# Decoder layer with three sub-layers: implied waits left out, four buffers for gated products, another split of the last expert products, new step order

### Which function is being tuned?

```python
x = _layernorm(x + _L0_attn_ref(x, L0_attn_Wq, L0_attn_Wk, L0_attn_Wv), axis=-1)
x = _layernorm(x + _L0_xattn_ref(x, ctx_1024, ctx_1024, ...), axis=-1)
x = _layernorm(x + _L0_ffn_ref(x, L0_ffn_W_A, L0_ffn_W_B, L0_ffn_W_up, L0_ffn_W_down), axis=-1)
...
# attention: softmax(q k^T) * 1/sqrt(128) @ v, one head
...
# cross attention: 8 heads of 16, gates from q, k, v; cs = cumsum(log_sigmoid(fg))
log_D = log_fg_mat + ig[..., None, :]
max_log_D = jnp.max(log_D, axis=-1, keepdims=True)
D = jnp.exp(log_D - max_log_D)
C = qk * D
normalizer = jnp.maximum(jnp.abs(C.sum(-1, keepdims=True)), jnp.exp(-max_log_D))
h = jnp.einsum('bhst,bhtd->bhsd', C / (normalizer + EPS), vh)
...
# experts: E = 8, K = 2, R = 64, F = 256
gate_hidden = jnp.einsum('nh,erh->ner', x, W_A)
scores = jnp.sqrt(jnp.sum(gate_hidden * gate_hidden, axis=-1))
topk_scores, topk_idx = jax.lax.top_k(scores, K)
topk_w = jax.nn.softmax(topk_scores, axis=-1)
g = jnp.einsum('ner,efr->nef', gate_hidden, W_B)
up = jnp.einsum('nh,efh->nef', x, W_up)
y = jnp.einsum('nef,ehf->neh', jax.nn.silu(g) * up, W_down)
out = jnp.einsum('neh,ne->nh', y, w_full)
```

### Which lines change?

Four things are changed together.

- Waits that other waits of the same kernel imply are left out, about 580 of them as executed, on ScalarE, VectorE, GpSimd and TensorE. A few remain with the first step of a group alone.
- The gated products `hid` of the blocks have four buffers instead of two, and no wait of their own for the `down` two blocks before.
- In the last unit, the second product of each expert was GpSimd's (ScalarE copied its input out of PSUM first). Now that holds for experts 0 to 2 alone; experts 3 to 7 have both products on VectorE, straight from PSUM. The last norm's small tiles have two buffers.
- The strings of letters of all engines are new.

```diff
 ORDER = {
-    "T": "apaaaapppppapappjpppppppppajqajmaaamamujaumqamumumqumauajqaauauaqqmjmamjmuahumqhumuhaqmjhuamuaahuaum"
...
+    "T": "apaaaapppppapapappjppppppppajqajmaaamamjuaumqamumumqumuaaqjauauaqjaqmjmamamuuqhmauhjumaqhumujhqamahua"
...
-    "G": "vcccavkkkjkankkvjknknaknkjvnkknankkkjvwnksnssssanskksvsjknnkaknjkvnknknakwkssssjsnsnsksssksvsanfkkff"
-         "fjknfnffffkfnwsssssnssnsefffffffffffffewfefefefffefffefefff",
...
+    "G": "vcccavkkkjkanvkkjknknakkjnkvknnankkkjvwknssnsssasnkkssjkvnnakkjnkvknnknawkkssjsvsnksnsskssssasnkkfff"
+         "jnkfnffffkffnwsssssnsnssefffffffeffwfffffeffffffffffff",
...
+    SHARED = 3
...
-        tanh, silu2, hid = ([hidden_rows[:, 2 * t + i, :] for i in range(2)] for t in range(3))
+        tanh, silu2 = ([hidden_rows[:, 2 * t + i, :] for i in range(2)] for t in range(2))
+        hid = [hidden_rows[:, 4 + i, :] for i in range(4)]
...
-        bn6c = sb("bn6c", [S, G, 6])
-        mv3 = sb("mv3", [S, G, 2])
+        bn6c = [sb(f"bn6c{i}", [S, G, 6]) for i in range(2)]
+        mv3 = [sb(f"mv3{i}", [S, G, 2]) for i in range(2)]
...
-                    "e": [(("all " + part, e, f), "T" + ("A" if part == "gate" or f else "") +
-                           ("G" if part == "up" and f else "V")) for e in range(E) for f in range(FB)
+                    "e": [(("all " + part, e, f), "T" + ("AV" if part == "gate" else "AG" if f and e < SHARED else "V")) for e in range(E) for f in range(FB)
...
                 elif step[0] == "rstd3":
                     g = FIRST[u] + step[1]
-                    if g:
-                        pool.wait_ge(*nmr3_out(g - 1))
+                    b = g % 2
                     pool.wait_ge(*mv3_out(g))
-                    pool.tensor_tensor(negmean3[:], mv3[:, :, 0], minusone[:, 0:G], ALU.mult).then_inc(negmean3_out.sem, 1)
-                    rstd(g, mv3, var3, rstd3, mv3_out, var3_out, rstd3_out, y_ready)
+                    if g >= 2:
+                        pool.wait_ge(*nmr3_out(g - 2))
+                        pool.wait_ge(*y_ready(g - 2))
...
                         pe.wait_ge(*maxrows1_out(g))
-                        pe.wait_ge(*gated(g, "arow"))
...
-                        pe.wait_ge(*cmat_out(2 * before + 1))
                         pe.wait_ge(*u_out(2 * before + 1))
...
-                        ins = pe.matmul(psT[:, 0:128], hid[n % 2][:, f * S:(f + 1) * S],
+                        ins = pe.matmul(psT[:, 0:128], hid[n % 4][:, f * S:(f + 1) * S],
...
                     act.wait_ge(*gu_ps(n))
-                    if n >= 2:
-                        act.wait_ge(*silu_out(n - 2))
                     act.activation(tanh[n % 2], psG[n % 2][:, 0:F], ACT.Tanh, scale=0.5).then_inc(tanh_out.sem, 1)
...
-                    if i >= 2:
-                        dve.wait_ge(*u_ps(i - 2))
+                    if i >= 2 and i % 2 == 0:
+                        dve.wait_ge(*u_ps(i - 1))
...
                     dve.wait_ge(*silu_out(n))
-                    if n >= 2:
-                        dve.wait_ge(*y_ps(n - 2))
-                    dve.tensor_tensor(hid[n % 2], silu2[n % 2], psG[n % 2][:, F:2 * F], ALU.mult)\
+
+                    dve.tensor_tensor(hid[n % 4], silu2[n % 2], psG[n % 2][:, F:2 * F], ALU.mult)\
```

More of the change, by code:

```diff
@@ L49 @@
-    "S": "lcllllbbbblxxxlbbxbbybbxbbybbxbbybbbbybbbbybbbyxxxbbxbbybbxbbybfbxbfbybbxbbybbxbbybbbbybbbbyxxbbbyxb"
-         "bxbbybbxbbybbxbbfybfbbbyfbbbyyfff",
+    "T": "apaaaapppppapapppjppppppppajqajmaaamamjuaumqamumumqumuaaqjauauaqjaqmjmamamuuqhmauhjumaqhumujhqamahua"
+         "umqamjmuamuaquhumqhmahjmuahuqmajahuauaqjrmmmamuauqhumuhqmhaumjhuamqajahuaumaxmamuaumgjqghmuahjumdqhg"
+         "umgujahqdmxahudmugmqdmgaumduaqgduahuxmqghdamgdhamghjmdghduxugdagjrqdgajaaumdugmdgxqadgdumgudamgdhqgx"
+         "madughaugdjmgdhqdmduhuamqjxhugugjqdgdmxgmdgmdgmdgduhxumgqdghdgmduhugdmqxghdgmdghdgdgxurdgdguqdgdgxud"
+         "ugdgdgdxgdgdgdhdgxegdeggdedhgdedexhggedgdgxhdgdgdedexgghdgdegedodgxgedgdgeedgdgxedgdgodgdgxedgdgdgde"
+         "deoeeeoeeeoeeeoeeeeeoeo",
@@ new lines @@
+    "A": "aaaaapappppppppppppajajmaamaaumuammumunmumuaajuaunajamamammuuhmauhumjhnumjuahamahuunmamamuamuuhunmhm"
+         "ahmujuhamjaahuunammamamuwuhumunhmhaumjhuamjaahuunmaamxamuumgghmuahumjhnumujdghgdamxahudmunmgdmgaumud"
+         "gduahuxmahgdamgdnhmghmdghduxugdagjdgajaaumudngmdgxwdgdumgudamadhggxmaudghungdmgdhdmduhuamjxuhgugnjdg"
+         "dmxgmdgmdgmdgduhxugmdghdgmdufhudgnmxgfhdgmdghdgdgxudgdgudgdgxudungdwgdgdxgdgdgdhdgxegdggdedhgdedexhg"
+         "gdgdgxhdgdgdedexgghdgdegdwdgxgedfdggeedfdggxdgdgfdgdgxedgdgdgddeeeeeeefeff",
@@ new lines @@
+    "V": "pvappppaiaiavjjjqvaqaqqaqqanqqjnjnjavqanqanqaqqhjqjnjqhhqnahnqvqanqqnanqahqnjqhjhjqhrnrqanqavwnqqaqn"
+         "aqhhwqjnjqjhhanqvaqnanqqagghjqqjnhqhjgqnhgvnqqggnqqnagqahgqgnhahgaghrgjrjjqqgngngwgqqngagnwqqggaghag"
+         "ngqqahnqjqhjggnhgfqfgngqgngfffqgqgjhfgffffqgqghnhgghrggrggqqgngwngwgnggngggegeggehgehggegfgfhgfgfeff"
+         "gghrggewfweogfgeffggefffggffggoeggegggeeoeeefofeefeoefeefoeeeeefoeffffof",
+    "G": "vcccavkkkjkanvkkjknknakkjnkvknnankkkjvwknssnsssasnkkssjkvnnakkjnkvknnknawkkssjsvsnksnsskssssasnkkfff"
+         "jnkfnffffkffnwsssssnsnssefffffffeffwfffffeffffffffffff",
@@ L51 @@
+    "S": "lcllllbbbblxxxlbbxbbybbxbbybbxbbybbbbybbbbybbxyxbxbbxbbybbxbbybfbxbfbybbxbbybbxbbybbbbybbxxbbybbbyxb"
+         "bxbbybbxbbybbxbbfybbfbbyfbbbyyfff",
 }
@@ L343, in decoder_kernel @@
         all_w = sb("all_w", [S, G, E])
-        bn6c = sb("bn6c", [S, G, 6])
-        mv3 = sb("mv3", [S, G, 2])
[L346 to L349, removed]
+        bn6c = [sb(f"bn6c{i}", [S, G, 6]) for i in range(2)]
+        mv3 = [sb(f"mv3{i}", [S, G, 2]) for i in range(2)]
+        var3 = [sb(f"var3{i}", [S, G]) for i in range(2)]
+        rstd3 = [sb(f"rstd3{i}", [S, G]) for i in range(2)]
+        negmean3 = [sb(f"negmean3{i}", [S, G]) for i in range(2)]
+        nmr3 = [sb(f"nmr3{i}", [S, G]) for i in range(2)]
         qkv_loaded = sem("qkv_loaded")
@@ L672, in routing_constants, with rstd @@
                                        channel_multiplier=-1, compare_op=ALU.is_ge, fill=0.0).then_inc(route_ready, 1)
-            def rstd(i, mv, var, out_, mv_stage, var_stage, out_stage, readers):
+            def rstd(i, mv, var, out_, mv_stage, var_stage, out_stage):
                 pool.wait_ge(*mv_stage(i))
-                if i:
-                    pool.wait_ge(*readers(i - 1))
                 pool.tensor_tensor(var[:], mv[:, :, 1], epsilon[:, 0:G], ALU.add).then_inc(var_stage.sem, 1)
@@ L691, in ab @@
                 elif step == "rstd1":
-                    rstd(g, mv1, var1, rstd1, mv1_out, var1_out, rstd1_out, x1_out)
+                    rstd(g, mv1, var1, rstd1, mv1_out, var1_out, rstd1_out)
                 elif step == "spread":
@@ L696, in ab @@
                         pool.wait_ge(rows_ready, 1)
-                    if g >= 2:
-                        pool.wait_ge(*mb_ps((g - 1) * HALVES - 1))
                     pool.tensor_tensor(decay_w[p][:], arow2[:].bitcast(F32).unsqueeze(1).to_broadcast([4 * GH, G, S]),
@@ L705, in ab @@
                     i = g * G + step[1]
-                    pool.wait_ge(*x1T_sb(g))
+                    if step[1] == 0:
+                        pool.wait_ge(*x1T_sb(g))
                     if i >= 2:
@@ L715, in ab @@
                     pool.wait_ge(*hvar_out(i))
-                    if i >= 2:
-                        pool.wait_ge(*hn_out(i - 2))
                     pool.tensor_tensor(hrstd[:, heads], hvar[:, heads], minushalf[:, 0:2 * H], ALU.pow)\
@@ L722, in ab @@
                         pool.wait_ge(outw_ready, 1)
-                    else:
-                        pool.wait_ge(*hn_out(i - 1))
                     pool.tensor_tensor(hscale[:].rearrange("p (b h) d -> p b h d", b=2),
@@ L730, in ab @@
                     pool.wait_ge(*mv2_out(2 * g + 1))
-                    if g:
-                        pool.wait_ge(*x2_out(g - 1))
                     pool.tensor_tensor(var2[:], mv2[:, :, 1], epsilon[:, 0:G], ALU.add).then_inc(var2_out.sem, 1)
@@ L772, in c @@
                     g = FIRST[u] + step[1]
-                    if g:
-                        pool.wait_ge(*nmr3_out(g - 1))
+                    b = g % 2
                     pool.wait_ge(*mv3_out(g))
-                    pool.tensor_tensor(negmean3[:], mv3[:, :, 0], minusone[:, 0:G], ALU.mult).then_inc(negmean3_out.sem, 1)
-                    rstd(g, mv3, var3, rstd3, mv3_out, var3_out, rstd3_out, y_ready)
+                    if g >= 2:
+                        pool.wait_ge(*nmr3_out(g - 2))
+                        pool.wait_ge(*y_ready(g - 2))
+                    pool.tensor_tensor(negmean3[b][:], mv3[b][:, :, 0], minusone[:, 0:G], ALU.mult).then_inc(negmean3_out.sem, 1)
+                    pool.tensor_tensor(var3[b][:], mv3[b][:, :, 1], epsilon[:, 0:G], ALU.add).then_inc(var3_out.sem, 1)
+                    pool.wait_ge(*var3_out(g))
```

(76 more changed lines are left out.)

4 lines of the change are left out of this document (removed).

### What does the profiler show before the change?

How to read it: one execution, slowest core, us unless ns; L and a number is a source line. 1 busy time by engine, 2 the same in 40 slices (tenths; PEclk the granted TensorE clock), 3 DMA queues, 4 the chain that set the end, 5 groups by cost and what they waited for, 6 DMA issues and landing times. The chain is left out here.

```text
span 493.8 us, 9063 instructions
## 1 busy us (share of the span) xinstructions
PE 400.6 (81%) x2682; PEld 281.7 (57%) x2706; DVE 357.4 (72%) x1076; ACT 244.1 (49%) x600; POOL 292.0 (59%) x319
## 2 busy tenths in 40 slices
PE   6858869887868879999869987998969889799840
PEld 4735435453434545567748655867857667586530
DVE  1744797798787887988897769988844478875860
ACT  2565464754644655665455635665523533653222
POOL 7241554566398863553588897744582477515771
PEclk9997997999878979999999997999987989899985
DMA  8980101001033012223544542756856757461111
GB/s 196 293 247 1 44 0 44 2 1 44 1 118 106 29 55 65 82 80 124 196 162 145 207 126 96 236 188 228 293 182 228 230 173 261 164 215 33 49 42 43
DMA packets 61361, 62.10 MB, mean 126 GB/s; under 512 B 6640, under 2 KB 49152, under 8 KB 61312
## 3 DMA queue, kind: packets, MB, share of 16 engines
q1 hardware_dynamic: 57728, 54.17, 33.0%
q0 software_dynamic: 3584, 7.35, 5.1%
HBM read 16.34 MB, written 14.88 MB: 63 GB/s over the span
## 5 line engine op out<-in xcount | busy, mean ns | idle before, releaser
L1021 PE MATMUL psG<-xsT,expert_w 128*128 128x128 f32 x616 | 85.9, 287 | 1.0 <-DMA expert_w<-wts 1.0
L1021 PEld LDWEIGHTS psG<-xsT,expert_w 128*128 128x128 f32 x616 | 79.7, 202 | 7.1 <-issue 4.0
L1036 PE MATMUL psT<-expert_w,hidden_rows 128*128 128x128 f32 x308 | 52.8, 296 | 16.4 <-DVE hidden_rows L1618 14.6
L1036 PEld LDWEIGHTS psT<-expert_w,hidden_rows 128*128 128x128 f32 x308 | 43.7, 200 | 38.5 <-DVE hidden_rows L1618 27.6
L709 POOL TENSOR_TENSOR qmask<-x1T,headmask 128x512 f32<-128x512 f32 x32 | 33.7, 1061 | 41.7 <-PE psB L942 29.4
L1145 ACT ACTIVATE decay<-psM 128x512 f32<-128x512 f32 x64 | 38.4, 600 | 36.0 <-PE psM L924 31.8
L718 POOL TENSOR_TENSOR hrstd<-hvar,minushalf 128x16 f32<-128x16 f32 x16 | 46.5, 2907 | 14.8 <-DVE hvar L1381 14.8
L924 PE MATMUL psM<-decay_x,decay_w 128*128 128x512 f32 x64 | 40.8, 638 | 15.0 <-issue 5.8
L1203 ACT ACTIVATE hidden_rows<-psG 128x256 f32<-128x256 f32 x77 | 29.5, 384 | 43.8 <-PE psG L1021 43.2
L1613 DVE SCALAR_TENSOR_TENSOR hidden_rows<-hidden_rows,psG 128x256 f32<-128x256 f32 x77 | 31.9, 414 | 17.6 <-ACT hidden_rows L1203 16.9
L1361 DVE SCALAR_TENSOR_TENSOR cmat<-psB,decay 128x512 f32<-128x512 f32 x52 | 34.5, 685 | 13.5 <-PE psB L942 7.4
(11 more groups left out here) (272 smaller groups left out, 931.2 us busy)
## 6 DMA issues: line engine op xcount, KB each, us to landing
expert_w<-wts SPq DMA_DIRECT2D x77, 384.0 KB, 2.7
chunk_rows<-xs_d SPq DMA_DIRECT2D x17, 256.0 KB
ys_d<-chunk_rows SPq DMA_DIRECT2D x17, 256.0 KB
xs_d<-zeros SPq DMA_DIRECT2D x14, 256.0 KB, 3.9
xin<-in_x SPq DMA_DIRECT2D x8, 256.0 KB, 3.2
cin<-in_ctx SPq DMA_DIRECT2D x8, 256.0 KB, 3.5
out<-y_out SPq DMA_DIRECT2D x8, 256.0 KB, 2.5
chunk_rows<-in_L_ffn_W_down SPq DMA_DIRECT2D x1, 1024.0 KB, 6.9
```

The costliest lines, as they stand in the source:

```text
L1021: ins = pe.matmul(psG[n % 2][:, c0:c0 + S], expert_w[n % AHEAD][:, s * F + f * 128:s * F + (f + 1) * 128], xsT[j % 2][:, i, :], start=True ...
L1036: ins = pe.matmul(psT[:, 0:128], hid[n % 2][:, f * S:(f + 1) * S], expert_w[n % AHEAD][:, 2 * F + f * D:2 * F + (f + 1) * D], start=(f == ...
```

### How fast was the old version?

| | |
|---|---|
| median of 3 runs | 496.12 us |
| the profiled execution | 495.58 us, span 493.8 us |
| mean granted TensorE clock | 0.926 |
| PE busy | 400.6 us (81%) |
| DVE busy | 357.4 us (72%), 1076 instructions |
| ACT busy | 244.1 us (49%) |
| POOL busy | 292.0 us (59%) |

### Did it help?

Slower: a run takes 0.71% more time than it did.

| | before | changed |
|---|---|---|
| median | 498.58 us (22 runs) | 501.78 us (22 runs) |
| lowest and highest | 492.9, 502.18 us | 497.14, 511.14 us |
| ratio | 1 | 1.0071, 95% interval 1.004 to 1.0101 |

A later series on one chip gave 503.42 us (6 runs) against 496.34 us (29 runs), ratio 1.017 (1.0112 to 1.0227). Both intervals lie above 1, so the cost is real; they do not touch each other, so its size is not settled between 0.7% and 1.7%. Some executions are disturbed, with a lower granted clock and a longer time: the medians count them, the ratios leave them out, and the first profiled execution of the changed kernel was one (511.14 us, clock 0.900). It is the shortest of that series' six, so it shows the smaller part of the cost.

A forecast was written before the change was run, and what follows sets the result against it. Up to about 470 us, hand-over chains between TensorE, ScalarE and VectorE were taken as the bound. Gains of 0.5 + 1 + 2.3 + 1.5 + 0.7 = 6.0 us took 496.1 to 490.1 us, range 483.5 to 496.0.

The forecast's parts named there:

- the step that failed most: The changed sequence of steps on all engines: most shift only a few places, allowed 0.7 us of gain as a guess.
- Waits and product buffers: Some 580 satisfied waits left out over four engines, 1 us; third and fourth product buffer in the blocks, 0.5 us.
- the norm's second buffer: Last norm: two buffers remove the variance's 1.48 us stall for the output of the group before, gain 1.5 us.
- The new split of the last products: Last expert products on VectorE at 0.69 us, not GpSimd at 1.27 us; ScalarE's copy falls away; gain 2.3 us.
- Two stalls of TensorE: Before the last down matmuls, 2.36 and 1.31 us: 3.67 us less two products of 0.69 us gives 2.3 us.
- The way to the other side: TensorE meets hand-overs 0.5 us later at some twenty places, giving 500 us; chance of slower 0.09.

### Why was the prediction wrong?

The change was forecast to make the kernel 6 us faster (490.1 us, range 483.5 to 496.0), and it is 0.7% slower: 501.78 against 498.58 us in 22 runs each. Part of the forecast gain was there; the step that failed most is the one that priced the new order at a gain of 0.7 us, as a guess. With the same waits, buffers and split, the old order took 493.58 us and the new one 503.42 us on one chip: a cost of 9.8 us. In the 22 runs the whole change cost less than in that series (ratio 1.0071 against 1.017), so the sizes below are those of that chip.

**The main cause is one letter of the new order,** that is, the place of one step in ScalarE's fixed list. On ScalarE the output of group 5's last norm stands ahead of the last tanh of the last unit. The output waits for a factor that GpSimd makes only behind its last gather, so the tanh, whose matmul had ended at 471.0 us, ran at 475.8 us; VectorE stood 5.07 us, TensorE 5.89 us, and the 16 down matmuls of the last expert then took 3.62 us, at a granted clock of 0.53. From the last gather to the end the changed kernel took 24.4 us, the kernel before 19.5 us. With that one output put behind the tanh, and nothing else, the changed kernel fell from 503.42 to 496.62 us on the same chip, ratio to before 1.017 (1.0112 to 1.0227) and 1.0011 (0.9973 to 1.0049), its last stretch to 19.9 us, and those matmuls to 2.02 us. The other way round, the letter put ahead of the tanh in the old order raised the last stretch from 19.5 to 25.4 us and the median from 493.58 to 496.67 us, though on another chip; the ratios to before are 0.9951 (0.9916 to 0.9987) and 1.0019 (0.9976 to 1.0062). By the two pairs of traces the letter costs 4.5 and 5.9 us of that stretch. The Trainium skill, "PSUM — Partial Sum Buffer", section "Engine vs sequencer instructions", calls the queues of ScalarE, VectorE and GpSimd strict FIFO. By that rule, the trace agrees: a tanh of 0.57 us whose input was ready stood behind an output of 1.65 us that was not.

**The rest of the new order seems to cost some 3 us more.** Without the bad letter it still took 496.62 us, against 493.58 us for the old order with the same few waits and the same split; the intervals of their ratios overlap a little (1.0011 (0.9973 to 1.0049) and 0.9951 (0.9916 to 0.9987)). The traces can't place it: the last gather ended at 473.1 and 472.5 us in the new order and at 470.5 us in the old one, but at 473.7 us in another trace of that same old body, where only the end of ScalarE's list differs. No run took the body's order apart; what in it costs time stays open.

**Waits and product buffers, forecast at 1 + 0.5 us, and the norm's second buffer, at 1.5 us: about right.** With these alone in the old order and the old split, the kernel took 492.79 us for 496.34, ratio 0.9956 (0.9915 to 0.9996), which is 2.2 us with 0.2 and 4.2 us as bounds, for 3.0 forecast. The norm's part shows in the trace: the 1.48 us that the variance stood for the output before it are gone, and the last stretch fell from 19.5 to 18.2 us. For the 1 us of the waits, no run shows what one satisfied wait costs; what the runs show is 398 instructions fewer, and some 0.9 us of the 2.2 us (an estimate, 2.2 less the norm's 1.3) for them and the product buffers together. With all of the waits, two product buffers and one set of norm tiles put back, the new order took 501.42 us on the second chip, ratio 1.0092 (1.0049 to 1.0136), between the two ratios of the changed kernel.

**The new split of the last products, forecast at 2.3 us: nothing that can be measured.** Put into the old order alone it took the ratio from 0.9956 to 0.9951. Two stalls of TensorE (2.36 and 1.31 us) were read as time that GpSimd's products cost. That holds for the first, which fell away. The row of the second names VectorE's weighted sum of expert 6 as what ended it. In the kernel before:

```profile
474.32 1.27 POOL L787 TENSOR_TENSOR xin<-probs,cin 128x512 f32<-128x512 f32 x1
...
475.20 1.13 DVE L1574 SCALAR_TENSOR_TENSOR x<-psM,all_w,x 128x128 f32<-128x128 f32 x4 [1.33 <-PE psM L1064]
```

GpSimd's product ended at 475.6 us, the weighted sum at 476.3 us; expert 7's down matmuls write to the same PSUM bank, so they wait for that sum. This stall did not go: with the split it grew to 3.71 us. VectorE took on five products of 0.69 us and worked without a gap, and that weighted sum stood behind combines. So TensorE stood 3.7 us in all with either split, and of the 2.4 us by which the last gather came earlier only 1.1 us reached the end. The sum took for granted that nothing else would end last there.

**The way to the other side was named, but not found.** It was put as twenty hand-overs in the body, each 0.5 us later. The part of it that the runs found was one hand-over in the tail, 4.5 and 5.9 us in the two pairs of traces. ScalarE's string ended in `eeefff` and now ends in `eefeff`. Reading those last letters would have shown an output of the norm ahead of the last tanh, and the profile before shows what such an output waits for: GpSimd's factors, ready at 477.3 us there, behind all of the gathers.

### What carries over to other kernels?

When a fixed order is changed, read the end of each engine's list by hand: an instruction that waits for a slow chain must not stand ahead of the last short one that others wait for; moving one step of four activations, 1.65 us, was worth 3 to 7 us of the median. A stall named after one engine is worth its length only if the engine that takes over the work has a gap there; ask who ends last afterwards, and whether the clock falls in the pause that is left. Measure the parts of a mixed change apart: here the waits and buffers gave 0.4%, the split nothing that could be measured, and the order took back more than both.

### What did the runs show of the hardware?

The same program starts in two ways. In the changed kernel's first profile and in that of the old order with the output ahead, the granted clock fell at 18 us from the start; in the others it first fell between 35 and 37 us. Two kernels of the old order that differ in one ScalarE letter at the very end, one of each kind (time windows; busy us of each engine with its count, granted clock, DMA share, GB/s), first the one with the late fall:

```profile
0.00:18.00 18.00, 12.20 (x60) 9.46 (x60) 6.71 (x31) 6.30 (x15) 11.62 (x44) 1.00 0.85 212
18.00:48.00 30.00, 21.83 (x140) 15.53 (x139) 16.00 (x46) 16.64 (x34) 8.29 (x8) 0.89 0.61 176
```

and the one with the early fall:

```profile
0.00:18.00 18.00, 11.99 (x59) 9.32 (x60) 6.51 (x31) 6.23 (x15) 11.62 (x44) 1.00 0.86 213
18.00:48.00 30.00, 22.74 (x97) 16.91 (x96) 13.25 (x39) 12.70 (x21) 8.28 (x8) 0.67 0.62 175
```

Until 18 us they did the same work. From 18 to 48 us the second had a mean clock of 0.67, that is 1.2 GHz for two thirds of the time, for 0.89 in the first, and has 97 matmuls in place of 140; by 42 us it was 4.5 us behind, and 3.2 us at the last gather. That is as much as the effect under study, and nothing in the two programs differs there; what decides between the two starts stays open. The Trainium skill, "TensorE: Matmul & The Clock Gate", section "Part 1: The HAM clock gate (the "warmup" mystery)", says of the first matmuls of a kernel that the number of slow ones differs from run to run. These traces show such a difference too, but later on, with the clock full up to 18 us in both. A single trace of this kernel is therefore no measure of a difference of 1%: the first trace of the changed kernel, with a span 15 us over the one before, was 12 us over the second trace of the same program, 9.6 us of it by the first scatter (153.9 against 144.3 us).
